# Routed experts in 39 blocks of 128 slots, with two weight buffers, in place of 23 blocks of 256 with one

**Profile.** One profiled execution on the slowest core, in us unless ns is written; L12 is line 12 of the kernel. 1 busy time (PEld: TensorE's weight loads), 2 busy tenths in 40 slices (PEclk: granted clock), 3 DMA queues, 4 the chain that ended last, 5 costly groups with the idle time before them and its releaser, 6 DMA issues.

```text
span 2305.6 us, 41861 instructions; the slowest of 8 cores (2291.8 to 2305.6 us)
## 1 busy us (share of the span) xinstructions
PE 2060.2 (89%) x15062; PEld 1172.6 (51%) x15062; DVE 1042.1 (45%) x1344; ACT 1193.4 (52%) x1804; POOL 368.9 (16%) x458
## 2 busy tenths in 40 slices
PE   4986998875899999999987989999999999999977
PEld 2653544432344444344443456666666666666654
DVE  5265888888655554554422754111111111111373
ACT  2464777666788888888996442222222222222222
POOL 2010000000000100100020000233333333333240
PEclk9998999885899999999999999999999999999989
DMA  9449666460679878977977310455335255511633
GB/s 156 107 93 180 138 129 130 107 177 1 87 129 145 134 142 116 143 141 101 156 176 154 124 60 10 156 183 183 96 124 183 68 171 174 171 29 31 211 101 146
DMA packets 74278, 291.79 MB, mean 127 GB/s; under 512 B 26641, under 2 KB 26929, under 8 KB 57442
## 3 DMA queue, kind: packets, MB, share of 16 engines
q0 software_dynamic: 42720, 180.50, 40.3%
q1 hardware_dynamic: 31362, 108.62, 15.1%
HBM read 453.54 MB, written 129.50 MB: 253 GB/s over the span
## 4 chain that ended last, share of the span: by engine, by line
PE 76%; DVE 8%; issue 6%; ACT 5%; DMA 4%; POOL 0%; DVEq 0%; ACTq 0%; SPq 0%; POOLq 0%
PE pst L680 18%; PE px L659 18%; PE pst L506 10%; PE py L525 9%; PE py L450 6%; PE py L445 3%; DVE qh L864 3%; PE px L465 3%; PE pst L564 3%; ACT att L758 2%; DMA v_rows<-vst 2%; PE pst L465 2%; PE pst L510 1%; ACT gap L730 1%; PE py L639 1%
## 5 line engine op out<-in xcount | busy, mean ns | idle before, releaser
L758 ACT ACTIVATE att<-pst 128x1024 bf16<-128x1024 f32 (+3 forms) x640 | 548.6, 893 | 78.8 <-PE pst L506 40.8
L810 ACT ACTIVATE hT<-px,b 128x256 bf16<-128x256 f32 x496 | 207.9, 471 | 665.1 <-PE px L659 663.2
L680 PE MATMUL pst<-wbuf,hT 128*128 128x512 bf16 x1984 | 447.0, 380 | 14.1 <-DVE xo L1223 14.0
L506 PE MATMUL pst<-qh,kh 128*128 128x512 bf16 (+3 forms) x1280 | 341.2, 349 | 44.6 <-ACT att L758 41.1
L659 PE MATMUL px<-xg,wbuf 128*128 128x256 bf16 x2944 | 325.1, 273 | 23.7 <-DVE xg L1110 23.6
L525 PE MATMUL py<-att,va 128*128 128x512 bf16 (+3 forms) x1280 | 334.8, 347 | 0.9 <-ACT att L758 0.9
L1110 DVE CAST xg<-py 128x512 bf16<-128x512 f32 x92 | 63.7, 692 | 571.2 <-PE py L639 571.2
L659 PEld LDWEIGHTS px<-xg,wbuf 128*128 128x128 bf16 x2944 | 286.4, 98 | 60.2 <-issue 27.3
L680 PEld LDWEIGHTS pst<-wbuf,hT 128*128 128x128 bf16 x1984 | 191.5, 98 | 227.2 <-issue 17.4
L1343 POOL DMA_INDIRECT wbuf<-ffn_w,widx x184 | 182.5, 992 | 460.8 <-PE py L639 230.6
L836 DVE TENSOR_REDUCE mx<-px 128x2 f32<-128x1024 f32 (+3 forms) x168 | 176.7, 1052 | 145.3 <-PE px L465 70.4
(11 more groups left out here) (183 smaller groups left out, 2111.7 us busy)
## 6 DMA issues: line engine op xcount, KB each, us to landing
ffn_w<-ffn_w POOLq DMA_DIRECT2D x72, 1024.0 KB, 16.7
v_rows<-vst SPq DMA_DIRECT2D x64, 256.0 KB, 8.2
va<-v_rows SPq DMA_DIRECT2D x8, 2048.0 KB, 26.4
wbuf<-ffn_w SPq DMA_DIRECT2D x16, 1024.0 KB, 5.6
y_rows<-yst SPq DMA_DIRECT2D x46, 256.0 KB
k_rows<-kT SPq DMA_DIRECT2D x8, 1024.0 KB, 12.4
kh<-k_rows SPq DMA_DIRECT2D x16, 512.0 KB, 7.4
xo<-x_own SPq DMA_DIRECT2D x16, 512.0 KB, 23.5
```

The source lines that it names most:

```text
L506: m = mm(x[:, h * 512:h * 512 + n], kh[p % 2][h][:, lo:lo + 128], qh[p % 2][h][:, q0:q0 + n], start=True, stop=not diagonal(g, i))
L680: x = mm(pst[a][:, dc * 512:(dc + 1) * 512], hT[:, hc * 256 + a * 128:hc * 256 + (a + 1) * 128], wbuf[:, col:col + 512], start=(hc == 0), ...
L758: e.activation(att[k % 4][:, o * 1024:(o + 1) * 1024].rearrange("p (h n) -> p h n", h=2)[:, :, 0:n], X[o][:].rearrange("p (h n) -> p h n", ...
L810: x = e.activation(hT[:, hc * 256:(hc + 1) * 256], ps[hp % 2][:, o * 256:(o + 1) * 256], AF.Gelu, bias=b1[:, col:col + 1])
```

**Starting point.**

- time, median of 3 runs: 2310.8 us (2308.93 to 2394.95)
- the profiled execution's span, slowest core: 2305.6 us (cores: 2291.8 to 2305.6)
- mean granted TensorE clock, core 2: 0.963
- PE busy: 2060.2 us (89%)
- ScalarE busy: 1193.4 us (52%)
- VectorE busy: 1042.1 us (45%)
- GpSimd busy: 368.9 us (16%)
- PE share of the chain that ended last: 76%
- W1 of the routed blocks, PE: 325.1 us, 2944 matmuls
- W2 of all blocks, PE: 447.0 us, 1984 matmuls

**Reference program.**

```python
x = layernorm(x + attention(x))        # 16 heads, causal; x is 4 x 4096 x 1024, f32
flat = x.reshape(T, 1024)
probs = softmax(flat @ router_w + router_b)
topk_probs, topk_idx = top_k(probs, 2)               # 2 of 8 experts for each token
weights = zeros_like(probs).at[arange(T)[:, None], topk_idx].add(topk_probs)
shared_out = gelu(flat @ sw1 + sb1) @ sw2 + sb2      # 1024 -> 2048 -> 1024
expert_out = gelu(flat @ rw1[e] + rb1[e]) @ rw2[e] + rb2[e]     # for each expert e
x = layernorm(x + shared_out + sum_e(weights[:, e] * expert_out[e]))
```

**Patch.** Blocks have 128 slots, and there are 2 x 2048 / 128 + 7 = 39 of them. Even blocks take their weights from `wbuf`, odd ones from a second buffer `wodd` of the same size, and chunk j of block i is gathered once block i - 2 has used it. It is skipped where blocks i and i - 2 have the same expert. `wodd` lies where `xo` was, so x1 is stored to DRAM in f32 before the routed blocks and loaded back over `wbuf` (as `xe`) once the last routed block has used it; the shared expert's second half has its weights in `wodd`. A block's result is one tile of 128 rows, in `pst[i % 2]`. The biases of the blocks are built in three parts.

```diff
-    NBLK = 2 * TC // 256 + NE - 1
+    NBLK = 2 * TC // 128 + NE - 1
...
+        with esR:
+            xo = esR.enter_context(nc.sbuf_tensor("xo", [128, NTT * D], F32))
+            wbuf = esR.enter_context(nc.sbuf_tensor("wbuf", [128, 8 * 4096], BF16))
+        wodd = sc("wodd", [128, 8 * 4096])
+        xe = sc("xe", [128, NTT * D], F32)
...
+            def rows_T(i, half):
+                if half == 0:
+                    e.wait_ge(d_row[i % 2].sem, d_row[i % 2].at(i))
...
                 for c in range(4):
-                    col = a * D + (4 * half + c) * 128
+                    col = i % 2 * D + (4 * half + c) * 128
...
-                            x = mm(ps[hp % 2][:, o * 256:(o + 1) * 256], wbuf[:, col:col + 128],
+                            x = mm(ps[hp % 2][:, o * 256:o * 256 + wide], wsb[:, col:col + 128],
                                    src[:, c, :], start=(c == 0), stop=(c == 7))
...
-                        for a in range(2):
+                        for a in ((0, 1) if kind == "s" else (i % 2,)):
...
-                    if 0 <= nxt < NBLK:
-                        rows_T(nxt, j)
+                    if 0 <= nxt < NBLK and j % 2 == 0:
+                        rows_T(nxt, j // 2)
...
+            for j in (2, 3, 4, 5):
+                stored(j)
+                weights(1, j)
+            for j in (0, 1, 2, 3):
+                used(3, j)
+                weights(0, j)
+            for j in (6, 7, 0):
+                stored(j)
+                weights(1, j)
+            for j in (4, 5, 6, 7):
+                used(3, j)
+                weights(0, j)
+            stored(1)
+            weights(1, 1)
+            for i in range(2, NBLK):
+                e.wait_ge(pe.sem, pe.at("xg", i - 2, 1))
+                rows(i)
                 for j in range(8):
-                    e.wait_ge(pe.sem, pe.at("h", b - 1, 2 * j + 1) if j < 4
-                              else pe.at("w2", b - 1, j - 4))
+                    used(4 + i - 2, j)
                     weights(i, j)
...
+            for t in range(8, NTT):
+                e.wait_ge(dve.sem, dve.at("x1", t))
+                x1_out(t)
+            for t in range(8):
+                e.wait_ge(dve.sem, dve.at("y", t // 2, t % 2))
+                x1_out(t)
             for i in range(NBLK):
                 b = 4 + i
                 if i == NBLK - 1:
                     for j in range(8):
-                        e.wait_ge(pe.sem, pe.at("h", b, 2 * j + 1) if j < 4 else pe.at("w2", b, j - 4))
+                        e.wait_ge(pe.sem, pe.at("h", b - 1, 2 * j + 1) if j < 4 else pe.at("w2", b - 1, j - 4))
                         shared_weights(1, j)
+                    for j in range(4):
+                        e.wait_ge(pe.sem, pe.at("h", b, 2 * j + 1))
+                        x1_back((j + 2) % 8)
...
+            for j in range(4, 8):
+                e.wait_ge(pe.sem, pe.at("w2", 4 + NBLK - 1, j - 4))
+                x1_back((j + 2) % 8)
```

More of the change, by code:

```diff
@@ L95, in emit @@
     x1_d = nc.dram_tensor("x1_rows", [TC, D], BF16, kind="Internal").ap()
-    y_d = nc.dram_tensor("y_rows", [NBLK * 256, D], BF16, kind="Internal").ap()
+    x1f_d = nc.dram_tensor("x1_rows_f", [TC, D], F32, kind="Internal").ap()
+    y_d = nc.dram_tensor("y_rows", [NBLK * 128, D], BF16, kind="Internal").ap()
     es = ExitStack()
@@ L160, in emit @@
         cuts = []
-        for n in (8, 8, NBLK, 8, 1, 128, 1):
+        for n in (8, 16, NBLK, 8, 1, 128, 1):
             cuts.append(consts[:, c0:c0 + n])
             c0 += n
-        c_e99, c_256, c_blk, c_jp, c_p, c_n, c_eps = cuts
-        xo = sc("xo", [128, NTT * D], F32)
-        wbuf = sc("wbuf", [128, 8 * 4096])
+        c_e99, c_128, c_blk, c_jp, c_p, c_n, c_eps = cuts
+        esR = ExitStack()
+        with esR:
[3 more added lines that the diff above has]
+        xe = sc("xe", [128, NTT * D], F32)
         wpv = wbuf[:, 0:8 * D].rearrange("p (c n) -> p c n", c=8)
@@ L205, in emit @@
         xg = [sc(f"xg{i}", [128, 8 * 256]) for i in range(2)]
-        xgv = [x[:].rearrange("p (c n) -> p c n", c=8) for x in xg]
+        xgv = [x[:, 0:1024].rearrange("p (c n) -> p c n", c=8) for x in xg]
         yst = [sc(f"yst{i}", [128, D]) for i in range(2)]
@@ L234, in emit @@
         d_xo = Count(nc, es, "dma_xo", table, 16)
-        d_w = [Count(nc, es, f"dma_w{j}", table, 16) for j in range(8)]
+        d_w = [[Count(nc, es, f"dma_w{a}{j}", table, 16) for j in range(8)] for a in range(2)]
+        d_xs = [Count(nc, es, f"dma_xs{q}", table, 16) for q in range(8)]
+        d_xl = [Count(nc, es, f"dma_xl{q}", table, 16) for q in range(8)]
         d_ws = [Count(nc, es, f"dma_ws{j}", table, 16) for j in range(8)]
         d_x1 = [Count(nc, es, f"dma_x1r{j}", table, 16) for j in range(3)]
-        d_row = Count(nc, es, "dma_row", table, 16)
+        d_row = [Count(nc, es, f"dma_row{a}", table, 16) for a in range(2)]
         d_y = [Count(nc, es, f"dma_y{j}", table, 16) for j in range(2)]
@@ L395, in weights_of, with weights_at @@
             kind, i = blocks[b]
-            d = d_w[j] if kind == "x" else d_ws[j]
+            d = d_w[i % 2][j] if kind == "x" else d_ws[j]
             return d.sem, d.at(i if kind == "x" else i // 4)
+        def weights_at(b):
+            kind, i = blocks[b]
+            return wodd if (i % 2 if kind == "x" else i >= 4) else wbuf
         def wcol(j):
@@ L588, in pe_program, with last_y @@
                         i.then_inc(pe.sem, pe.step("logits"))
+            def last_y(b, a):
+                if blocks[b - 1][0] == "s":
+                    return ("y", b - 1, a)
+                return ("y", b - 1 if blocks[b - 1][1] % 2 == a else b - 2,
+                        a if blocks[b - 2][0] == "s" and blocks[b - 1][1] % 2 != a else 0)
             def count():
@@ L672, in pe_program @@
                             e.wait_ge(act.sem, act.at("h", b, hc // 2))
-                        for a in range(2):
+                        for a in ((0, 1) if kind == "s" else (i % 2,)):
                             if hc == 0 and b:
-                                e.wait_ge(dve.sem, dve.at("y", b - 1, a))
+                                e.wait_ge(dve.sem, dve.at(*last_y(b, a)))
                             elif hc == 0 and a == 0:
                                 e.wait_ge(dve.sem, dve.at("proj", NTT - 1))
+                            row = hc * 256 + (a * 128 if kind == "s" else 0)
                             for dc in range(2):
                                 col = wcol(4 + j) + (hc % 4) * 1024 + dc * 512
-                                x = mm(pst[a][:, dc * 512:(dc + 1) * 512],
-                                       hT[:, hc * 256 + a * 128:hc * 256 + (a + 1) * 128],
-                                       wbuf[:, col:col + 512], start=(hc == 0),
+                                x = mm(pst[a][:, dc * 512:(dc + 1) * 512], hT[:, row:row + 128],
+                                       wsb[:, col:col + 512], start=(hc == 0),
                                        stop=(hc == 15 and kind == "x"))
@@ L808, in act_program @@
                         hc = 2 * hp + o
[L809 to L812, removed]
+                        n = 256 if kind == "s" else 128
+                        bias = b1s[:, hc:hc + 1] if kind == "s" else b1[:, i * 16 + hc:i * 16 + hc + 1]
+                        x = e.activation(hT[:, hc * 256:hc * 256 + n],
+                                         ps[hp % 2][:, o * 256:o * 256 + n], AF.Gelu, bias=bias)
                     x.then_inc(act.sem, act.step("h", b, hp))
@@ L1103, in dve_program, with rows_T @@
                               ps[2 + q % 2][0:16, :]).then_inc(dve.sem, dve.step("wT", q))
[L1105 to L1108, removed]
+            def rows_T(i, half):
+                e.wait_ge(pe.sem, pe.at("xg", i, half))
+                if half == 0 and i >= 2:
                     e.wait_ge(pe.sem, pe.at("h", 4 + i - 2, 7))
-                e.tensor_copy(xgv[i % 2][:, 4 * half:4 * half + 4, a * 128:(a + 1) * 128],
+                e.tensor_copy(xgv[i % 2][:, 4 * half:4 * half + 4, :],
                               ps[2 + half][:].rearrange("p (c n) -> p c n", c=4)
-                              ).then_inc(dve.sem, dve.step("xg", i, quarter))
+                              ).then_inc(dve.sem, dve.step("xg", i, half))
             def combine(t):
-                xs = xo[:, t * D:(t + 1) * D]
+                xs = xe[:, t * D:(t + 1) * D]
                 e.wait_ge(d_g[t % 2].sem, d_g[t % 2].at(t, 1))
-                e.wait_ge(dve.sem, dve.at("x1", NTT - 1) if t >= 8 else dve.at("y", t // 2, t % 2))
+                e.wait_ge(d_xl[t // 2].sem, d_xl[t // 2].at("all"))
                 e.scalar_tensor_tensor(xs, gy[t % 2][:, 0:D], w0[:, t:t + 1], xs, ALU.mult,
@@ L1156, in one_hots, with block_bias @@
                 e.tensor_scalar_mul(part_a[k], part_a[k], c_p).then_inc(dve.sem, dve.step("part_a", k))
-            def block_bias(x):
-                B = rank3(b1[:, 0:NBLK * 16], 16)
```

(96 more changed lines are left out.)

66 lines of the change are left out of this document (31 added, 35 removed).

**Forecast.** TensorE was taken to bound the routed blocks. From 2311 us, less 118 for the blocks, plus 8 (gelu), 14 (reloads), 18 (end) and 3 (start), came 2236; leaning a little higher, 2243 us, range 2215 to 2285.

**Effect.** Run time went up by 1.9%.

The changed kernel takes 2353.5 us (median of 4 runs, 2349.72 to 2388.97) against 2309.9 us (2306.41 to 2394.95) for the kernel before: a ratio of 1.0189, 95% interval 1.0161 to 1.0217. 2243 us and a range to 2285 us had been forecast.

A forecast was written before the change was run, and what follows sets the result against it.

The forecast's parts named there:

- What bounds the stretch: Routed blocks: TensorE is the bound, a block starting every 29.89 us with only 1.05 us of it idle.
- what a block costs: New routed block: W2 about 7 us, W1 7.2, transposes 0.4; 14.6 us a block, 569 us for 39, 118 less.
- the 1.05 us wait for the rows' cast: TensorE's idle time in each routed block before the change; it should go, since the rows are cast earlier.
- The gelu hardly adds to this: W1 of routed blocks: gelu 0.57 us a pair against 0.9 of W1; two banks just enough with handoffs, 8 us in all.
- The reloads: Expert weights in routed blocks, loaded twice (16.8 MB): 2 us for each of seven changes of expert, 14 in all.
- the start: The kernel's start: costs 3 us more.
- the way to no gain: Doubled reloads at 300 GB/s or less, token rows queuing behind: 10 us at each of seven changes, time near 2300 us.
- The end: After the routed blocks: x1 returns behind the shared weights, so TensorE's 14.0 us wait at the first addition grows by 18.

The follow-up runs named there:

- the repetition of the changed kernel: The changed kernel run again with nothing altered: 2420.7 and 2412.7 us, against 2307.7 us for the kernel before (ratio 1.0467).

**Why the prediction was wrong.**

It said 2243 us, and the kernel takes 2353.5. The main cause, shown: with 9 GpSimd gathers in every 15 us, most of which copy nothing, TensorE's counts reach ScalarE late on the four cores of one die, mostly by 1 to 2.5 us and at most by 9.5; W1 has two PSUM banks and no slack, so a pair's gelu that starts late stops TensorE, and a block takes 17.4 to 17.7 us there in place of 14.9, about 100 us over 39 blocks. Without the gathers of weights the kernel took 2245.1 us and the dies ended within 13 us of each other; with all of them issued but none copying it took 2352.8 us; and the kernel of 256-slot blocks, brought to the same rate of gathers by empty ones, went from 2306.6 to 2373.3 us.

- **What bounds the stretch, and what a block costs: right on one die.** The block was put at 14.6 us, with 8 us over the whole for the gelu, so 14.8. On the other, undisturbed die it is 14.9 us against 29.89 before, W1 is issued in 7.5 us (7.2 forecast), the 1.05 us wait for the rows' cast is gone. That die's slowest core ended at 2261.4 us, inside the range of 2215 to 2285.
- **The step that failed.** "The gelu hardly adds to this ... with the handoffs the two banks are just enough, say 8 us in all." The gelu itself was well sized: 0.57 us was forecast for a pair and 0.63 measured, against 0.9 us of matmuls. The handoff was not. Even on the undisturbed die it cost 0.4 us a block, some 16 us in all (with four banks a block there takes 14.50 us instead of 14.90), and on the late die about 100 us more. In the kernel before the handoff had 0.91 us of slack, which was read as one that costs nothing in itself, and "just enough" leaves none. On core 1 TensorE stood 80.0 us for the gelu and 18.9 us more beside it, put down to issue. The slack was a cushion that the change used up, while it nearly doubled what pressed on it: 0.33 gathers a us became 0.60, since every block issues its eight gathers whether or not it needs them, and no term of the sum looked at GpSimd.
- **The warning stood in the trace, on cores that were not read.** All rows that the prediction used are of core 2. In the same execution of the kernel before, ScalarE starts 2 to 11 of the 184 pairs late on cores 4 to 7, by up to 1.5 us, and the slack kept the loss under 5 us.
- **The handoff is late, not the matmul.** With W1 over four banks TensorE issued four pairs in 3.7 us without a break while ScalarE began the second 3.12 us after the block's start, and the profiled time fell from 2420.7 to 2308.9 us on the same chip. In the profile this hides: the matmul is recorded as ended, and ScalarE's row says only that it idled until TensorE. The Trainium skill, Perfetto Trace Analysis, "Tensor Engine Instruction (MATMUL, LD_WEIGHTS)", says that a matmul's recorded end is an estimate and that its count goes out only when PSUM has acknowledged the writes, and has then to spread to the engines. The trace agrees: on a core of the late die the count of a pair changed 1.10 us after its last matmul's recorded end, and ScalarE started 0.08 us after the count; on a core of the other die the count came 0.01 us after the recorded end.
- **The reloads: right mechanism, too small.** 14 us were allowed, and 3 for the start. On core 5, the 603.2 us between first and last matmul are 38 blocks of 14.91, 7.5 us of W1 and some 29 us more; other cores of that die have up to 40, and in the repetition of the changed kernel up to 69. Part of it is what was named as the way to no gain: the token rows queue behind the doubled reloads. That was priced at 70 us; TensorE's waits for the rows came to 14.1 to 22.3 us on the undisturbed die, and to 43.0 us in the repetition.
- **The end: right mechanism, too small.** x1 comes back behind the shared weights and holds up the first addition. TensorE's wait for it was to grow by 18 us and went from 14.0 to 41.2 us on core 1, by 27: the last result of the routed blocks is stored behind part of x1, and only then can the results be gathered.
- **The way to no gain was looked for in the wrong resource.** The one that was named is about bytes. TensorE was busy 22.1 us of 25 in a window at 364 GB/s and 22.8 in one at 23 GB/s; what counted was the number of gathers.

What stays open: which part of a gather (GpSimd's descriptors, its small packets, or its completion counts) holds TensorE's counts back, and why on one die only. No run separated these.

**What to carry to other kernels.**

Before you halve an iteration, list what is issued once an iteration whether it does work or not, skipped gathers and their semaphores above all, and take their rate as a cost. Where a handoff has slack in the trace, its true latency is not visible there; if a change removes the slack, put a wide margin on it or add a buffer in the same change (here two more PSUM banks brought the profiled time from 2420.7 down to 2308.9 us). And read a run's cores one by one, the kernel before included, before you predict: its late die was the one that nobody had read. In the changed kernel a die that gained 48 us and one that lost 47 (medians of their cores, 2252.0 and 2344.7 us against 2300.3 and 2298.1) look like one small loss in the slowest core's time.

**What the hardware showed that was not expected.**

- The lateness was on cores 0 to 3 in the first executions and in the repetition of the changed kernel and on cores 4 to 7 on two other chips, on all four cores of the die, with the dies' mean granted clocks over the whole span within 0.005 of each other. On the other die not one pair of the routed blocks was late, in any of the eight traces.
- It was there before the change: in the kernel before, at 0.33 gathers a us, on cores 4 to 7.
- A gather that copies nothing is not free. GpSimd spends 0.99 us on it, like on one that copies 1 MB, and with all gathers skipped the queue still ran 27383 packets in 400 us at a share of 8.0%.
- The effect is not in proportion: 1 gather in a block of 15 us added 0.35 us to it, 5 added 0.6, 9 added 2.6 (the first on another chip than the second).
- With four banks, in the block shown of core 1, TensorE stopped inside a run of 16 matmuls that has no wait, with 70 matmuls of the block issued (idle of 0.43 and 0.30 us put down to issue).
